# Alibi attention: values in two blocks per unit in place of four, and each projection's bank emptied in its own slot

## What was changed

The products with V of a unit, before one block per query tile (4, 8, 12 and 16 matmuls, in four slots), become two blocks of 20 matmuls (tiles 0 and 3, then tiles 1 and 2), in the slots +8 and +9; `turned` holds two units, 8 tiles in place of 4. ScalarE and VectorE read each projection in the slot in which TensorE makes it, in place of one slot later, and at other places in their order. On TensorE the Q and the output projection come ahead of the slot's transposes. The counts at the end of the function (`pv`: two per unit) follow.

```diff
@@ -1469,13 +1469,14 @@
     s = g.s
     HD = 64
     PAIRS = 8
     NU = PAIRS * B
     KT = T // P
     NT = NU * KT
-    TURN, VALUES = 4, 6
+    TURN, VALUES = 4, 8
     Q, K, V, OUT = -5, -4, 1, 10
     slope = [float((2 ** -0.5) ** (h + 1)) for h in range(2 * PAIRS)]
     half = (slice(0, HD), slice(HD, P))
@@ -1518,7 +1519,7 @@
         kl = sb("k_lo", [P, 4, T], F32R)
         v = sb("v_pair", [P, 4, KT, P], F32)
         probs = sb("probs", [P, 2, KT, 2, T], F32)
-        turned = sb("turned", [P, 4, 2, T], F32)
+        turned = sb("turned", [P, 2 * KT, 2, T], F32)
         low = sb("low", [P, 4, 2], F32)
         sums = sb("prob_sums", [P, 4, 2], F32)
         recip = sb("recip", [P, 4, 2], F32)
@@ -1575,26 +1576,8 @@
                     n, pair, b = at
                     if n >= 2:
                         act.wait_ge(s["out"].sem, s["out"].at(n - 1))
-                    act.wait_ge(s["pv"].sem, s["pv"].at(KT * (n + 1)))
+                    act.wait_ge(s["pv"].sem, s["pv"].at(2 * (n + 1)))
                     nc.scalar.activation(o_sb[:, n % 2], o_ps[:], ACT.Copy).then_inc(s["raw"].sem, 1)
-                if at := unit(j, Q + 1):
-                    n, pair, b = at
-                    if n >= 4:
-                        act.wait_ge(s["scores"].sem, s["scores"].at(8 * (n - 3)))
-                    act.wait_ge(s["mm"].sem, s["mm"].at(2 * n + 1))
-                    nc.scalar.activation(qh[:, b], pj[:], ACT.Identity, scale=q_scale[:, pair:pair + 1]
-                                         ).then_inc(s["hi"].sem, 1)
-                if at := unit(j, K + 1):
-                    n, pair, b = at
-                    act.wait_ge(s["mm"].sem, s["mm"].at(2 * n + 2))
-                    nc.scalar.activation(kh[:, b], pj[:], ACT.Copy).then_inc(s["hi"].sem, 1)
-                if at := unit(j, V + 1):
-                    n, pair, b = at
-                    if n >= 4:
-                        act.wait_ge(s["pv"].sem, s["pv"].at(KT * (n - 3)))
-                    act.wait_ge(s["v_mm"].sem, s["v_mm"].at(n + 1))
-                    nc.scalar.activation(v[:, b].rearrange("p t d -> p (t d)"), pj[:], ACT.Copy
-                                         ).then_inc(s["vg"].sem, 1)
                 if at := tile(j - 1):
                     m, n, qt = at
                     w = (qt + 1) * P
@@ -1605,13 +1588,31 @@
                         p = probs[:, n % 2, qt, h, 0:w]
                         nc.scalar.activation(p, p, ACT.Exp, bias=low[:, m % 4, h:h + 1], scale=-1.0,
                                              accum_out=sums[:, m % 4, h:h + 1]).then_inc(s["exp"].sem, 1)
+                if at := unit(j, Q):
+                    n, pair, b = at
+                    if n >= 4:
+                        act.wait_ge(s["scores"].sem, s["scores"].at(8 * (n - 3)))
+                    act.wait_ge(s["mm"].sem, s["mm"].at(2 * n + 1))
+                    nc.scalar.activation(qh[:, b], pj[:], ACT.Identity, scale=q_scale[:, pair:pair + 1]
+                                         ).then_inc(s["hi"].sem, 1)
+                if at := unit(j, K):
+                    n, pair, b = at
+                    act.wait_ge(s["mm"].sem, s["mm"].at(2 * n + 2))
+                    nc.scalar.activation(kh[:, b], pj[:], ACT.Copy).then_inc(s["hi"].sem, 1)
+                if at := unit(j, V):
+                    n, pair, b = at
+                    if n >= 4:
+                        act.wait_ge(s["pv"].sem, s["pv"].at(2 * (n - 3)))
+                    act.wait_ge(s["v_mm"].sem, s["v_mm"].at(n + 1))
+                    nc.scalar.activation(v[:, b].rearrange("p t d -> p (t d)"), pj[:], ACT.Copy
+                                         ).then_inc(s["vg"].sem, 1)
                 if (at := tile(j - TURN)) and evacuated(at[0])[0] == "turn_act":
                     m, n, qt = at
+                    if n >= 2:
+                        act.wait_ge(s["pv"].sem, s["pv"].at(2 * (n - 1)))
+                    act.wait_ge(s["turned"].sem, s["turned"].at(m + 1))
                     w = (qt + 1) * P
-                    if m >= 4:
-                        act.wait_ge(s["pv"].sem, s["pv"].at(m - 3))
-                    act.wait_ge(s["turned"].sem, s["turned"].at(m + 1))
-                    nc.scalar.activation(turned[:, m % 4, :, 0:w], ring[:, place["turned", m] % 3, :, 0:w], ACT.Copy
+                    nc.scalar.activation(turned[:, m % (2 * KT), :, 0:w], ring[:, place["turned", m] % 3, :, 0:w], ACT.Copy
                                          ).then_inc(s["turn_act"].sem, 1)
                 if (at := unit(j, OUT + 2)) and at[1] == PAIRS - 1:
                     n, pair, b = at
@@ -1634,23 +1635,6 @@
                     if pair >= 2:
                         dve.wait_ge(s["mm"].sem, s["mm"].at(2 * B * (pair - 1)))
                     nc.vector.tensor_copy(wh[:, r, :, 0], w_raw[:, r]).then_inc(s["w_hi"].sem, 1)
-                if at := unit(j, OUT + 1):
-                    n, pair, b = at
-                    dve.wait_ge(s["out"].sem, s["out"].at(n + 1))
-                    if pair == 0:
-                        nc.vector.tensor_copy(acc[:, b], pj[:]).then_inc(s["added"].sem, 1)
-                    else:
-                        nc.vector.tensor_tensor(acc[:, b], acc[:, b], pj[:], ALU.add).then_inc(s["added"].sem, 1)
-                if at := unit(j, Q + 1):
-                    n, pair, b = at
-                    dve.wait_ge(s["hi"].sem, s["hi"].at(2 * n + 1))
-                    nc.vector.scalar_tensor_tensor(ql[:, b], pj[:], q_scale[:, pair:pair + 1], f32(qh[:, b]),
-                                                   ALU.mult, ALU.subtract).then_inc(s["lo"].sem, 1)
-                if at := unit(j, K + 1):
-                    n, pair, b = at
-                    dve.wait_ge(s["hi"].sem, s["hi"].at(2 * n + 2))
-                    nc.vector.tensor_tensor(kl[:, b], pj[:], f32(kh[:, b]), ALU.subtract
-                                            ).then_inc(s["lo"].sem, 1)
                 if at := tile(j):
                     m, n, qt = at
                     w, col = (qt + 1) * P, first_col[qt]
@@ -1666,18 +1650,35 @@
                             accum_out=low[:, m % 4, h:h + 1]).then_inc(s["max"].sem, 1)
                 if (at := tile(j - TURN)) and evacuated(at[0])[0] == "turn_dve":
                     m, n, qt = at
+                    if n >= 2:
+                        dve.wait_ge(s["pv"].sem, s["pv"].at(2 * (n - 1)))
+                    dve.wait_ge(s["turned"].sem, s["turned"].at(m + 1))
                     w = (qt + 1) * P
-                    if m >= 4:
-                        dve.wait_ge(s["pv"].sem, s["pv"].at(m - 3))
-                    dve.wait_ge(s["turned"].sem, s["turned"].at(m + 1))
-                    nc.vector.tensor_copy(turned[:, m % 4, :, 0:w], ring[:, place["turned", m] % 3, :, 0:w]
+                    nc.vector.tensor_copy(turned[:, m % (2 * KT), :, 0:w], ring[:, place["turned", m] % 3, :, 0:w]
                                           ).then_inc(s["turn_dve"].sem, 1)
+                if at := unit(j, Q):
+                    n, pair, b = at
+                    dve.wait_ge(s["hi"].sem, s["hi"].at(2 * n + 1))
+                    nc.vector.scalar_tensor_tensor(ql[:, b], pj[:], q_scale[:, pair:pair + 1], f32(qh[:, b]),
+                                                   ALU.mult, ALU.subtract).then_inc(s["lo"].sem, 1)
+                if at := unit(j, OUT):
+                    n, pair, b = at
+                    dve.wait_ge(s["out"].sem, s["out"].at(n + 1))
+                    if pair == 0:
+                        nc.vector.tensor_copy(acc[:, b], pj[:]).then_inc(s["added"].sem, 1)
+                    else:
+                        nc.vector.tensor_tensor(acc[:, b], acc[:, b], pj[:], ALU.add).then_inc(s["added"].sem, 1)
                 if at := tile(j - 1):
                     m, n, qt = at
                     if m >= 4:
                         dve.wait_ge(s["weighted"].sem, s["weighted"].at(2 * (m - 3)))
                     dve.wait_ge(s["exp"].sem, s["exp"].at(2 * (m + 1)))
                     nc.vector.reciprocal(recip[:, m % 4], sums[:, m % 4]).then_inc(s["recip"].sem, 1)
+                if at := unit(j, K):
+                    n, pair, b = at
+                    dve.wait_ge(s["hi"].sem, s["hi"].at(2 * n + 2))
+                    nc.vector.tensor_tensor(kl[:, b], pj[:], f32(kh[:, b]), ALU.subtract
+                                            ).then_inc(s["lo"].sem, 1)
                 if (at := unit(j, OUT + 2)) and at[1] == PAIRS - 1:
                     n, pair, b = at
                     dve.wait_ge(s["act"].sem, s["act"].at(b + 1))
@@ -1759,36 +1760,38 @@
                         mm = nc.tensor.transpose(out[:, h, keys], probs[:, n % 2, qt, h, keys], g.identity)
                 mm.then_inc(s["turned"].sem, 1)
 
-            def values(at):
-                m, n, qt = at
-                b = n % B
-                if qt == 0:
+            def values(at, block):
```

(32 more changed lines are left out.)

## What the kernel has to compute

```python
def _L1_attn_ref(x, w_qkv, w_out, b_out):
    HEADS, DIM_HEAD = 16, 64
    SCALE = DIM_HEAD ** (-0.5)
    b, n, _ = x.shape                       # 4, 512, 128
    q, k, v = jnp.split(x @ w_qkv, 3, axis=-1)
    q, k, v = map(to_heads, (q, k, v))
    q = q * SCALE
    sim = jnp.einsum('bhid,bhjd->bhij', q, k)
    rel = -jnp.abs(i[None, :] - i[:, None]).astype(sim.dtype)
    sim = sim + rel[None, :, :] * slopes
    sim = jnp.where(causal, mask_value, sim)
    attn = jax.nn.softmax(sim, axis=-1)
    out = jnp.einsum('bhij,bhjd->bhid', attn, v)
    out = out.transpose(0, 2, 1, 3).reshape(b, n, HEADS * DIM_HEAD)
    return out @ w_out + b_out
```

## Where the time went without the edit

| | |
|---|---|
| median of 3 runs | 1923.89 us (1923.27 to 1925.54) |
| the profiled execution: its own time | 1924.15 us |
| its span in the profile | 1922.4 us |
| TensorE busy in the span | 1695.4 us (88%) |
| VectorE, ScalarE, GpSimd busy | 1297.3, 1181.0, 491.6 us |
| 100 us within this attention (630 to 730 us): TensorE, VectorE, ScalarE, GpSimd busy | 96.81, 65.44, 62.88, 72.12 us |
| granted TensorE clock there, as a share of full speed | 1.00 |
| first and last scores matmul (L1747) of this attention | 529.0 and 906.6 us |
| one unit of it: start of a tile's 128-wide scores at slot 0, and of the same a unit later | 730.30 and 742.37 us |
| in the unit between: start of Q's and of K's projection (L1715) | 740.90 and 743.68 us |

### Its profile

One profiled execution on the slowest core, in us unless ns is written; L12 is line 12 of the kernel. 1 busy time (PEld: TensorE's weight loads), 2 busy tenths in 40 slices (PEclk: granted clock), 3 DMA queues, 4 the chain that ended last, 5 costly groups with the idle time before them and its releaser, 6 DMA issues. The chain is left out here.

```text
span 1922.4 us, 31271 instructions
## 1 busy us (share of the span) xinstructions
PE 1695.4 (88%) x9522; PEld 1006.2 (52%) x9522; DVE 1297.3 (67%) x2361; ACT 1181.0 (61%) x2319; POOL 491.6 (26%) x507
## 2 busy tenths in 40 slices
PE   5699978999699999999899878999999868987997
PEld 3233326788366666666678633333333225734786
DVE  2688834776466666666588778888888535525687
ACT  2277775888466666666555526777777754244554
POOL 1000004222167777777223320000000000001232
PEclk8699998999799999999899978999999978897999
DMA  2411002221100000000042022000000000000321
GB/s 104 147 62 35 26 2 71 86 66 44 44 4 4 4 4 4 2 1 2 27 142 82 23 89 84 19 18 18 18 18 21 2 0 1 1 0 25 114 82 44
DMA packets 42249, 73.99 MB, mean 38 GB/s; under 512 B 8524, under 2 KB 23940, under 8 KB 38532
## 3 DMA queue, kind: packets, MB, share of 16 engines
q1 hardware_dynamic: 42140, 72.63, 11.5%
HBM read 57.96 MB, written 13.85 MB: 37 GB/s over the span
## 5 line engine op out<-in xcount | busy, mean ns | idle before, releaser
L601 ACT ACTIVATE probs<-scoresT 128x512 f32<-128x512 f32 x768 | 416.4, 594 | 165.9 <-PE scoresT L699 158.6
L626 DVE TENSOR_REDUCE neg_max<-scores 128x2 f32<-128x1024 f32 x384 | 459.5, 1223 | 83.4 <-PE scores L687 82.3
L1132 PE MATMUL up_ps<-h_parts,w_up_parts 128*128 128x512 f32 x1200 | 304.1, 404 | 6.7 <-DVE hidden L1263 5.3
L1564 POOL TENSOR_SCALAR probs<-probs,recip 128x128 f32<-128x128 f32 (+3 forms) x256 | 274.1, 1084 | 114.3 <-DVE recip L1680 114.2
L1132 PEld LDWEIGHTS up_ps<-h_parts,w_up_parts 128*128 128x128 f32 x1200 | 233.0, 195 | 62.3 <-DVE hidden L1263 7.0
L699 PE MATMUL scoresT<-q_stack,k_stack 64*128 64x512 f32 x768 | 194.4, 503 | 39.1 <-ACT probs L601 38.2
L1274 DVE TENSOR_TENSOR hidden_parts<-hidden,hidden_parts 128x512 fp32r<-128x512 f32 x232 | 162.0, 717 | 75.6 <-ACT hidden_parts L1189 68.5
L1140 PE MATMUL down_ps<-hidden_parts,w_down_parts 128*128 128x512 f32 x792 | 204.4, 400 | 3.6 <-DVE hidden_parts L1274 3.5
L710 PE MATMUL values<-probs,v_group 128*32 128x512 f32 x1536 | 206.8, 611 | 0.4 <-ACT probs L601 0.4
L699 PEld LDWEIGHTS scoresT<-q_stack,k_stack 64*128 64x128 f32 x768 | 72.9, 186 | 254.3 <-ACT probs L601 235.5
L687 PE MATMUL scores<-k_stack,q_stack 62*128 62x512 f32 x768 | 167.6, 454 | 35.3 <-DVE neg_max L626 14.6
(11 more groups left out here) (236 smaller groups left out, 2340.4 us busy)
## 6 DMA issues: line engine op xcount, KB each, us to landing
weights_of<-scratch_comb SPq DMA_DIRECT2D x25, 1024.0 KB, 4.7
q_stack<-scratch_q SPq DMA_DIRECT2D x32, 96.0 KB
k_stack<-scratch_k SPq DMA_DIRECT2D x32, 96.0 KB
scratch_q<-hi SPq DMA_DIRECT2D x12, 256.0 KB, 3.0
scratch_k<-hi SPq DMA_DIRECT2D x12, 256.0 KB, 3.4
q_stack<-max_parts SPq DMA_DIRECT2D x192, 4.0 KB
q_stack<-scratch_q SPq DMA_DIRECT2D x64, 48.0 KB
k_stack<-scratch_k SPq DMA_DIRECT2D x64, 48.0 KB
```

The source lines that it names most:

```text
L601: nc.scalar.activation(probs[:, kt, j], st_ps[:, (TILES * gp + t) % ST_BANKS], ACT.Exp, scale=scale).then_inc(s["exp"].sem, 1)
L626: nc.vector.tensor_reduce(neg_max[:, gp % 2].rearrange("p (h c) -> p h c", h=2)[:, :, u], sc_ps[:, ring_slot(p, name)], X, ALU.max, negate ...
L1132: mm = nc.tensor.matmul(up_ps[:, n % 4], wup[:, q, w_part, k, t * P:(t + 1) * P], hp[:, h_part, cols(c)], start=w_part + h_part == 0, stop ...
L1564: nc.gpsimd.tensor_scalar(probs[:, n % 2, qt, h, 0:w], probs[:, n % 2, qt, h, 0:w], recip[:, m % 4, h:h + 1], None, ALU.mult).then_inc(s[" ...
```

## Measured

The kernel now needs 0.51% more time.

The changed kernel takes 1936.25 us (median of 4 runs, 1932.33 to 1937.81) against 1924.72 us (4 runs, 1923.27 to 1927.81): ratio 1.0051, 95% interval 1.0039 to 1.0063. By the ratio it is slower by about 10 us, by the two medians by 11.5 us. The profiled execution took 1932.33 us, its span 1930.5 us, so 8.1 us more than the profiled span of before.

The account below looks back on a forecast made before the run. TensorE, busy 96.81 of 100 us, was taken as the bound; -0.30 - 0.20 + 0.10 + 1.05 = +0.65 us per unit over about 31 of 32 units gave +20 us: 1944 us, range 1930 to 1956.

Parts of the forecast that it names:

- the Q projection waits for VectorE's add: On VectorE the add follows tile 2's copy, so the next Q waits for its bank: TensorE idle about 1.05 us per unit.
- Two blocks of matmuls with V in place of four: On TensorE, a block has about 0.15 us of its own; two blocks fewer save 0.30 us per unit.
- K's wait: K projection's 0.40 us wait on q_lo shrinks as Q precedes its slot's transposes; 0.2 us left, 0.2 us saved.
- The output projection: On TensorE, now right behind the scores, it gets about 0.1 us of wait on its evacuated values.
- The clock: TensorE's clock, full before the change: no effect expected.
- GpSimd's division: The division on GpSimd has four slots of slack: no effect expected.
- The rival side: VectorE's add is in time after all; TensorE keeps savings of 0.7 us per unit, about 1902 us; chance of faster 0.10.

## Looking back

### Why the prediction was right, and where a term was off

The prediction said slower, 1944 us with a range from 1930 to 1956; measured were 1936.25 us against 1924.72 us. The direction came from a wait that the runs confirm, but the rise was 11.5 us by the medians and about 10 us by the ratio, not 20 us. Point by point:

**The main cause: the Q projection waits for VectorE's add.** The changed VectorE program copies the transposes of tile 2 before it adds the output projection, TensorE makes those transposes only behind the output projection, and the next Q needs the bank that the add frees. The prediction laid this chain at 2.65 us from the transposes to Q and the wait at 1.05 us per unit. In the trace after the change it is 2.62 us (739.02 to 741.64), and TensorE was through with the scores ahead of Q at 740.65: a wait of 0.99 us. With only the add moved ahead of the copy, and all else of the change kept, the kernel took 1910.36 us (ratio to the kernel before 0.9919, 0.989 to 0.9947) against 1.0051 with the change: about 25 us, or 1.3%, hang on the place of this one instruction. A unit falls from 12.38 to 11.43 us, by 0.95 us. It does so in 28 of the 31 steps from unit to unit, which makes 27 us (the first two and the last are shorter in both and hardly change); the first matmul behind the attention starts 26.4 us earlier (904.04 in place of 930.41 us). The Trainium skill's page "PSUM — Partial Sum Buffer", section "Engine vs sequencer instructions", says that the queues of ScalarE, VectorE and GpSimd are strictly first in, first out; the trace agrees: the output projection's matmuls had ended at 739.18 (738.05 + 1.13), and the add started only at 740.81, at the end of the copy ahead of it (739.94 to 740.90; the two records overlap a little).

**Two blocks of matmuls with V in place of four save TensorE 0.30 us per unit, as forecast.** The blocks of 4, 8, 12 and 16 took 0.37 + 0.59 + 0.80 + 1.03 = 2.79 us from start to next start, in the changed kernel the two of 20 take 1.24 + 1.25 = 2.49 us (732.71 to 733.95, 735.98 to 737.23). Each block with the scores behind it, in the kernel before:

```profile
732.50 0.88 PE L1773 MATMUL values<-turned,v_pair 128*64 128x128 f32 x12
733.30 0.39 PE L1747 MATMUL ring<-k_hi,q_hi 64*128 64x256 f32 x2
...
735.33 1.09 PE L1773 MATMUL values<-turned,v_pair 128*64 128x128 f32 x16
736.36 0.44 PE L1747 MATMUL ring<-k_hi,q_hi 64*128 64x384 f32 x2
...
741.78 0.66 PE L1773 MATMUL values<-turned,v_pair 128*64 128x128 f32 x8
742.37 0.33 PE L1747 MATMUL ring<-k_hi,q_hi 64*128 64x128 f32 x2
```

But the saving is not the effect of this part. The kernel before with two blocks alone took 1934.13 us, ratio 1.0044 (1.0029 to 1.0059): slower. The block of 8 had lain between the Q and the K projection and filled 0.59 us of the time in which ScalarE and VectorE read Q; without it K's wait grew from 0.40 to 0.99 us on the line of the matmuls, and the unit from 12.07 to 12.37 us (-0.30 + 0.59 = +0.29). In the changed kernel a block of 4 ahead of Q covers 0.37 us of Q's wait, and a block of 8 ahead of K all of K's: with four blocks put back, it took 1927.99 us in place of 1936.25. The prediction booked the two blocks as a saving alone; what they uncover entered it only within its figures for the two waits, without being named.

**K's wait is the term that was mis-sized.** The K projection may write the bank only when VectorE has made `q_lo`, the low part of Q, from it. The prediction took K's wait from the idle time on the matmul's line, 0.40 us, and had 0.2 us of it left, a gain of 0.20 us. By starts the wait was larger and the rest smaller. From the transposes of tile 0 to K it was 0.83 us before (742.85 to 743.68) and 0.34 us after (731.48 to 731.82): a gain of 0.49 us. Where K never waits (the changed kernel with four blocks) the two starts are 0.19 us apart, so the wait went from 0.64 to 0.15 us. Three readings were off. First, the idle time on a PE line counts from the modelled end of the matmul before. The weight loads of the same K, in the kernel before, show the wait nearly whole. The chain from Q to K there, and ScalarE's copy in it:

```profile
740.90 0.95 PE L1715 MATMUL proj<-h_parts,w_parts 128*128 128x512 f32 x3
...
741.24 1.02 ACT L1614 ACTIVATE turned<-ring 128x1024 f32<-128x1024 f32 x1 [1.46 <-PE ring L1759]
742.16 0.68 ACT L1585 ACTIVATE q_hi<-proj,alibi 128x512 fp32r<-128x512 f32 x1
...
742.85 0.44 PE L1759 MATMUL ring<-consts_keep,probs 128*128 128x128 f32 x2
...
743.68 0.53 PEld L1715 LDWEIGHTS proj<-h_parts,w_parts 128*128 128x128 f32 x3 [0.63 <-DVE q_lo L1647]
```

The page "Perfetto Trace Analysis" of the Trainium skill, section "Tensor Engine Instruction (MATMUL, LD_WEIGHTS)", says that a matmul's reported end is computed from the instruction's size and an SBUF delay. The trace agrees that the end is no measure of when TensorE is free: the record of tile 0's transposes lasts 0.44 us, and where nothing is waited for K starts 0.19 us after their start. Second, the prediction kept the 2.78 us from Q to K of the kernel before. There ScalarE read Q 0.31 us after its matmuls had ended (741.85 to 742.16), directly behind its copy of tile 3's transposes, which began at 741.24 and took 1.02 us. In the changed order Q is read ahead of that copy, 0.09 us after the matmuls' end (742.58 to 742.67), and K follows Q after 2.56 us (741.64 to 744.20):

```profile
742.67 0.69 ACT L1596 ACTIVATE q_hi<-proj,alibi 128x512 fp32r<-128x512 f32 x1 [2.50 <-PE proj L1716]
...
744.20 0.97 PE L1716 MATMUL proj<-h_parts,w_parts 128*128 128x512 f32 x3
```

That ScalarE's copy was the cause is read from the two traces; no run moved it alone. Third, the prediction put TensorE's work between the two at about 2.6 us; by starts it is 2.56 - 0.15 = 2.41 us. The second and the third error nearly cancel, so that its rest of 0.2 us came close to 0.15 us by luck; the missing gain is the first one, in the wait of before.

**The output projection** got its forecast 0.1 us: it starts 0.82 us after the scores of tile 2 (737.23 to 738.05), which in the kernel before take 0.71 us (736.36 to 737.07). The clock did nothing, as forecast: it was granted in full (1.00) in both traces from 730 to 830 us. Nor did GpSimd's division: the waits for it, as the weight loads show them between 540 and 900 us, were 7.3 us in all before and 0.7 us after.

The sum with the measured terms is -0.30 - 0.49 + 0.11 + 0.99 = +0.31 us per unit, which is what the units differ by (12.07 and 12.38 us). The prediction counted 31 units; of the 31 steps from unit to unit 28 have about this length. From the first unit's scores to the last unit's that makes 8.3 us, the difference of the two profiled spans being 8.1 us. The forecast +0.65 us was too large by 0.34, of which K's wait is 0.29.

**The rival side** of the prediction (the add in time after all, savings of 0.7 us per unit, about 1902 us) did not happen with the change, but it is what the kernel with the add moved shows: 1910.36 us, 8 us above that figure. The 0.7 us do not follow from the prediction's own terms: without the new wait they add up to -0.30 - 0.20 + 0.10 = -0.40 us, 12 us in all. Measured were 12.07 - 11.43 = 0.64 us per unit, so the 0.7 came near by luck, K's larger gain making up for what the terms lack. The first matmul behind the attention starts 18.1 us earlier than in the kernel before (904.04 in place of 922.13 us); the profiled span is 14.9 us shorter, and the ratio says 16 us, with an interval of 10 to 21. The 3.2 us that this one execution lost behind the attention no run explains.

The parts of the change do not add. Two blocks alone cost 0.44%, the new orders alone (the change with four blocks) 0.15% (interval -0.04 to 0.33), both 0.51%; and with the add in time, four blocks take 1912.27 us and two 1910.36. What a part is worth depends on which wait the work it moves had been covering.

### What to carry to other kernels

When several results share one PSUM bank, the instruction that frees the bank belongs in its engine's order ahead of anything that waits for later TensorE work: here one add behind one copy cost 0.95 us in each of 28 steps from unit to unit. Before work of TensorE is merged or moved, list the waits next to its old place: work between a producer and the matmul that needs its readers' result hides their time, and takes it along when it goes. Measure a TensorE wait from start to start against a unit in which it doesn't occur, or on the weight loads, not by the idle time of the matmul's line.

### What was not expected of the hardware's records

A wait of TensorE can be missing from the idle times that the profile prints: in the changed kernel the K projection waits 0.15 us per unit (0.34 us between two starts that stand 0.19 us apart where nothing is waited for), and neither its matmuls nor its weight loads show idle time. Only the starts show it. And one wait can bear two names and two sizes: the Q projection's wait for VectorE's add, 0.99 us from start to start, is 0.90 us "for VectorE" on the matmul's line, and 1.3 us "issue" on its weight loads, counted there from the end of the load before (740.30 to 741.61), while the scores' matmuls still ran.
